# An attention and ternary feed-forward block on one core: what VectorE and TensorE each do to prepare the ternary weights, the bias column of the query-key product, and the orders of all engines

## What was changed

The step that adds the bf16 weight to `diff` moves from a second matmul per tile to a seventh step of `quantise`. W_q^T b_k becomes column 256 of the product A, with b_k copied behind the key weights; b_q·b_k is formed on VectorE and summed over the partitions by one matmul. The load order and every engine's list are new.

```diff
-RATIO_STEPS = 6
+RATIO_STEPS = 7
-        bqr = sb("bqr", [P, 2, P])
+        bqk = sb("bqk", [P, 2])
+        wqbk = sb("wqbk", [P, DC])
-        wqkv = sb("wqkv", [P, 3, 2, D], scope=attention)
+        wqkv = sb("wqkv", [P, 3, 2, D + 2], scope=attention)
 # sync: loads in order
-            load_x(0)            # both halves
-            wmod 0:2D; wqkv 0:2 (one transfer); wout; wqkv 2; wmod 2D:3D
-            load_x(1)
-            load_w(0), load_w(1), wmod 3D:6D, load_w(2) ... load_w(5)
+            load_x(0, 0), load_x(0, 1), load_x(1, 0)
+            load_modulation(0)   # wmod 0:2D
+            load_w(0)
+            load_modulation(1)   # wmod 2D:3D
+            load_query_key()     # two transfers
+            load_out(), load_value()
+            load_w(1), load_w(2), load_w(3), load_x(1, 1)
+            load_w(4), load_modulation(2), load_w(5)
 # vector
             def bias_columns():
                 dve.wait_ge(s_cols, 1)
-                dve.tensor_copy(bqr[:, :, :], cols[:, 0, :, 2:3].to_broadcast([P, 2, P])).then_inc(s_bqr, 1)
+                dve.tensor_copy(wqkv[:, 1, :, D:D + 1], cols[:, 0, :, 3:4]).then_inc(s_bk, 1)
+                link(dve.tensor_tensor(bqk[:, 0:1], cols[:, 0, 0, 2:3], cols[:, 0, 0, 3:4], ALU.mult))
+                dve.scalar_tensor_tensor(bqk[:, 1:2], cols[:, 0, 1, 2:3], cols[:, 0, 1, 3:4], bqk[:, 0:1],
+                                         ALU.mult, ALU.add).then_inc(s_bqr, 1)
 # queries_lo: after Alo
+                dve.tensor_copy(wqbk[:, dc:dc + 1], ps[:, D:D + 1]).then_inc(s_A, 1)
 # quantise, last steps
+                elif step == 6:
+                    ins = dve.tensor_tensor(diff[:, k % NDIFF, :], diff[:, k % NDIFF, :], wq[:, c, :], ALU.subtract)
                 else:
-                    ins = dve.tensor_tensor(diff[:, k % NDIFF, :], diff[:, k % NDIFF, :], wq[:, c, :], ALU.subtract)
+                    ins = dve.tensor_tensor(diff[:, k % NDIFF, :], diff[:, k % NDIFF, :], wq[:, c, :], ALU.add)
 # tensor
             def query_key(dc):
-                    ins = pe.matmul(ps[:, 0:D], wqkv[:, 0, j, dc * P:(dc + 1) * P],
-                                    wqkv[:, 1, j, :], start=(j == 0), stop=(j == 1))
+                    ins = pe.matmul(ps[:, 0:D + 1], wqkv[:, 0, j, dc * P:(dc + 1) * P],
+                                    wqkv[:, 1, j, 0:D + 1], start=(j == 0), stop=(j == 1))
             def vectors():
-                for dc in range(DC):
-                    for j in range(2):
-                        pe.matmul(ps[:, dc:dc + 1], wqkv[:, 0, j, dc * P:(dc + 1) * P],
-                                  cols[:, 0, j, 3:4], start=(j == 0), stop=(j == 1))
-                for j in range(2):
-                    pe.matmul(ps[:, DC:DC + 1], bqr[:, j, :], cols[:, 0, j, 3:4], start=(j == 0), stop=(j == 1))
+                pe.matmul(ps[:, DC:DC + 1], ones[:, :], bqk[:, 1:2], start=True, stop=True)
             def w_t(k, half):
-                    pe.matmul(dst, wq[:, c, cols_t], identb[:, :], start=True, stop=False)
-                    ins = pe.matmul(dst, diff[:, k % NDIFF, cols_t], identb[:, :], start=False, stop=True)
+                    ins = pe.matmul(dst, diff[:, k % NDIFF, cols_t], identb[:, :], start=True, stop=True)
 # tensor: list of calls up to the first q_keys
-            warm(5); columns(); warm(5)
-            modulation("modA"); wo_t(); modulation_t("modAT"); modulation("modG"); warm(2)
-            z_t("zT", 0, 0); modulation_t("modGT"); query_key(0); value_weights(); z_t("zT", 0, 1)
-            key_bias(); query_key(1); gate_rows(); vectors(); q_keys(0, 1, 0)
+            warm(5); warm(3); columns(); warm(2); warm(2); warm(2)
+            modulation("modA"); warm(2); modulation_t("modAT"); z_t("zT", 0, 0); z_t("zT", 0, 1)
+            modulation("modG"); modulation_t("modGT"); query_key(0); wo_t(); query_key(1)
+            vectors(); value_weights(); q_keys(0, 0, 0); key_bias(); gate_rows(); q_keys(0, 1, 0)
 # vector: the steps of quantise(0, ...) and their neighbours near the start
-            modulation_rows(1); stats_of(2); modulation(1); stats_of(3); gate(GA); normalise(2); diagonals()
-            input_hi(0, 0); queries_lo(0); quantise(0, SUMS); value_weights_lo(); input_hi(0, 1)
+            stats_of(2); modulation(0); modulation_rows(1); quantise(0, SUMS); modulation(1)
+            input_hi(0, 0); quantise(0, 0); gate(GA); quantise(0, 1); diagonals(); quantise(0, 2)
+            queries_lo(0); quantise(0, 3); queries_lo(1); input_hi(0, 1)
...
```

More of the change, by code:

```diff
@@ L210, in build @@
         s_bqr = sem("s_bqr")
+        s_bk = sem("s_bk")
+        s_Alo = sem("s_Alo")
         s_mv = sem("s_mv")
@@ L313, in _, with load_x, load_modulation, load_query_key @@
             out_v = out_d.rearrange("b (p i) d -> b p (i d)", p=P)
[L315 to L319, removed]
+            def load_x(b, half):
+                i = TB // 2 * half
+                sp.dma_start(x[:, b * TB + i:b * TB + i + 2, :].rearrange("p i d -> p (i d)"),
+                             x_v[b, :, i * D:(i + 2) * D]).then_inc(d_x[2 * b + half], 16)
+            def load_modulation(part):
+                a, z_ = ((0, 2), (2, 3), (3, 6))[part]
+                sp.dma_start(wmod[:, :, a * D:z_ * D], wmod_v[:, :, a * D:z_ * D])                  .then_inc((d_modA, d_modG, d_modB)[part], 16)
+            def load_query_key():
+                for m in (1, 0):
+                    sp.dma_start(wqkv[:, m, :, 0:D], wqkv_v[:, m, :, :]).then_inc(d_wqk, 16)
+            def load_value():
+                sp.dma_start(wqkv[:, 2, :, 0:D], wqkv_v[:, 2, :, :]).then_inc(d_wv, 16)
+            def load_out():
+                sp.dma_start(wout[:, :, :], wout_d.rearrange("(o p) d -> p o d", p=P)).then_inc(d_wout, 16)
             def load_w(k):
@@ L334, in broadcast, with spread_bias, spread_gate, store @@
                              dram.rearrange("r p -> (r p)").partition_broadcast(P)).then_inc(landed, 16)
-            load_x(0)
[L337 to L341, removed]
-            load_x(1)
[L343 to L350, removed]
+            def spread_bias():
+                broadcast(gcb, s_gcb, gcb_d, d_gcbs, gcbB, d_gcb)
+            def spread_gate():
+                broadcast(gbc, s_gbc, gb_d, d_gbs, gbB, d_gb)
+            def store(n):
                 sp.wait_ge(s_out, n + 2)
@@ L354, in _ @@
                              x[:, n:n + 2, :].rearrange("p i d -> p (i d)")).then_inc(d_out, 16)
+            load_x(0, 0)
+            load_x(0, 1)
+            load_x(1, 0)
+            load_modulation(0)
+            load_w(0)
+            load_modulation(1)
+            load_query_key()
+            load_out()
+            load_value()
+            load_w(1)
+            load_w(2)
+            load_w(3)
+            load_x(1, 1)
+            load_w(4)
+            load_modulation(2)
+            load_w(5)
+            spread_bias()
+            spread_gate()
+            store(0)
+            store(2)
+            store(4)
+            store(6)
             sp.wait_ge(d_out, 16 * NT // 2)
@@ L418, in _ @@
             rstd_of(1)
+            input_lo(0, 0)
+            input_lo(0, 1)
             rstd_of(2)
             rstd_of(3)
[L421 to L422 removed]
+            values_lo(0)
             input_lo(1, 0)
[L424 removed]
+            input_lo(1, 1)
+            add_bias(0)
             values_lo(1)
[L426 removed]
             values_lo(2)
             values_lo(3)
[L429 removed]
             add_bias(1)
             values_lo(4)
+            values_lo(5)
             add_bias(2)
[L433 removed]
             add_bias(3)
[L435 to L436 removed]
             add_bias(4)
             add_bias(5)
+            values_lo(6)
+            add_bias(6)
+            inverse_deviation2(0)
+            inverse_deviation2(1)
             values_lo(7)
[L440 removed]
             inverse_deviation2(2)
[L442 removed]
             inverse_deviation2(3)
[L444 removed]
             input_lo(2, 0)
             input_lo(2, 1)
+            add_bias(7)
             inverse_deviation2(4)
@@ L470, in _, with load_rows @@
         def _(act):
-            act.dma_start(rows[0:2, :], c_d).then_inc(d_rows, 16)
-            act.dma_start(rows[2:5, :], bqkv_d.rearrange("(r d) -> r d", r=3)).then_inc(d_rows, 16)
-            act.dma_start(rows[5:6, :], bout_d.rearrange("(r d) -> r d", r=1)).then_inc(d_rows, 16)
+            def load_rows():
+                act.dma_start(rows[0:2, :], c_d).then_inc(d_rows, 16)
+                act.dma_start(rows[2:5, :], bqkv_d.rearrange("(r d) -> r d", r=3)).then_inc(d_rows, 16)
+                act.dma_start(rows[5:6, :], bout_d.rearrange("(r d) -> r d", r=1)).then_inc(d_rows, 16)
             def exp_c():
@@ L595, in product_hi @@
                 act.activation(ghi[b][:, c * CT + t, :], ps[:, :], ACT.Copy).then_inc(s_ghi, 1)
+            load_rows()
             exp_c()
+            cast(0)
+            input_chunk("zT", 0, 0)
+            input_chunk("zT", 0, 1)
             wo_copy()
```

(350 more changed lines are left out.)

118 lines of the change are left out of this document (34 added, 84 removed), and 30 rows, old and new, of the table _ORDER.

## What the kernel has to compute

```python
h = _layernorm(x) * (1 + ca) + sa
x = x + ga * attention(h)          # q, k, v = h @ w_qkv.T + b_qkv; softmax(q k^T / 16) v; @ w_out.T + b_out
h = _layernorm(x) * (1 + cb) + sb
# feed-forward, hidden width 1024; w_gate_up is 2048x256, w_proj is 256x1024
w = w_fp32.astype(bf16);  w_g = w.reshape(-1, 64)
scale = clip(mean(abs(w_g)), 1e-8);  q = clip(round(w_g / scale), -1, 1)
w_hat = (q * scale)
wq = w + (w_hat - w)               # in bf16, so both roundings count
g = silu(gate) * up;  g = g * rsqrt(mean(g * g) + eps)
x = x + gb * (g @ wq_proj.T)
```

## The kernel as it stood

| what | value |
|---|---|
| median of three runs | 124.72 us |
| profiled execution, its own time / its span | 125.4 us / 123.6 us |
| busy: PE, DVE, ACT, POOL | 113.8 (92%), 97.3 (79%), 77.7 (63%), 53.7 us (43%) |
| 20 to 70 us: PE busy, DVE busy (sum of six stretches) | 49.05, 45.82 us of 50 |
| 100 to 124 us: PE busy, DVE busy | 20.21, 12.72 us |
| granted TensorE clock, mean | 0.996 |
| chain that ended last, largest shares | PE 58%, issue 12%, DVE 12%, DMA 5% |

### Profiler output for the unedited kernel

The page is one execution under the profiler, slowest core; times in us unless marked ns, Lnnn a source line. Parts: engine busy times, 40 slices in busy tenths (PEclk is TensorE's granted clock), DMA queues, the critical chain, the costliest instruction groups (busy, mean ns, idle before and its releaser), DMA issues.

```text
span 123.6 us, 2357 instructions
## 1 busy us (share of the span) xinstructions
PE 113.8 (92%) x766; PEld 98.8 (80%) x766; DVE 97.3 (79%) x246; ACT 77.7 (63%) x192; POOL 53.7 (43%) x73
## 2 busy tenths in 40 slices
PE   6597999999999969999999999994999999999980
PEld 6465998878898968989999777882778779999980
DVE  0553899969999589999997999999988648367532
ACT  3001478695999729897779989792799399400000
POOL 5330355051622095955419235873443448662000
PEclk9999999999999999999999999999999999999998
DMA  3899997000010200000000000000000000022222
GB/s 126 246 364 407 406 411 219 37 0 0 1 8 0 85 0 0 5 0 0 5 0 5 0 0 0 0 3 0 0 0 5 1 0 0 3 87 85 88 85 85
DMA packets 4888, 8.55 MB, mean 69 GB/s; under 512 B 1414, under 2 KB 1932, under 8 KB 4876
## 3 DMA queue, kind: packets, MB, share of 16 engines
q1 hardware_dynamic: 4864, 8.39, 19.0%
q10 hardware_dynamic: 12, 0.01, 0.1%
HBM read 7.35 MB, written 1.05 MB: 68 GB/s over the span
## 4 chain that ended last, share of the span: by engine, by line
PE 58%; issue 12%; DVE 12%; DMA 5%; ACT 4%; SPq 3%; POOL 3%; DVEq 0%; POOLq 0%
PE bank L1318 14%; PE bank L1377 13%; PE bank L1397 12%; DMA wmod<-in_L_wmod 5%; DVE bank L953 3%; PE bank L1270 2%; PE bank L1212 2%; PE bank L1224 2%; PE bank L1364 2%; PE bank L1240 1%; ACT hhi L497 1%; PE bank L1365 1%; PE bank L1344 1%; PE bank L1288 1%; PE bank L1386 1%
## 5 line engine op out<-in xcount | busy, mean ns | idle before, releaser
L1377 PE MATMUL bank<-hhi,wguT 128*128 128x512 f32 x64 | 26.1, 408 | 2.0 <-DVE hlo L814 1.8
L414 POOL TENSOR_TENSOR acc<-acc,sq 128x512 f32<-128x512 f32 x14 | 19.1, 1362 | 15.1 <-ACT sq L589 14.8
L1377 PE MATMUL bank<-hlo,wguT 128*128 128x512 f32 x64 | 25.2, 394 | 0.0
L1377 PEld LDWEIGHTS bank<-hhi,wguT 128*128 128x128 f32 x64 | 12.0, 188 | 5.5 <-issue 2.2
L1397 PE MATMUL bank<-wprT,ghi 128*128 128x256 f32 x64 | 15.5, 284 | 0.0
L1397 PE MATMUL bank<-wprT,glo 128*128 128x256 f32 x64 | 15.5, 283 | 0.0
L1377 PEld LDWEIGHTS bank<-hlo,wguT 128*128 128x128 f32 x64 | 12.0, 188 | 2.4
L953 DVE TENSOR_TENSOR bank<-bank,sg 128x512 f32<-128x512 f32 x16 | 10.8, 689 | 3.1 <-PE bank L1377 2.5
L959 DVE TENSOR_TENSOR glo<-bank,ghi 128x512 fp32r<-128x512 f32 x16 | 10.6, 682 | 3.1 <-ACT ghi L595 3.1
L408 POOL TENSOR_TENSOR hlo<-h,hhi 128x512 fp32r<-128x512 f32 x6 | 7.7, 1287 | 11.6 <-ACT hhi L497 9.2
L589 ACT ACTIVATE sq<-bank 128x512 f32<-128x512 f32 x14 | 8.7, 625 | 6.0 <-DVE bank L953 6.0
(11 more groups left out here) (139 smaller groups left out, 304.5 us busy)
## 6 DMA issues: line engine op xcount, KB each, us to landing
raw<-in_L_ffn_w_gate_up SPq DMA_DIRECT2D x4, 512.0 KB, 8.8
x<-in_L_attn_hidden_states SPq DMA_DIRECT2D x4, 256.0 KB, 5.3
raw<-in_L_ffn_w_proj SPq DMA_DIRECT2D x2, 512.0 KB, 4.7
out<-x SPq DMA_DIRECT2D x4, 256.0 KB, 2.0
wmod<-in_L_wmod SPq DMA_DIRECT2D x1, 768.0 KB, 9.3
wmod<-in_L_wmod SPq DMA_DIRECT2D x1, 512.0 KB, 6.1
wqkv<-in_L_attn_w_qkv SPq DMA_DIRECT2D x1, 512.0 KB, 6.8
wout<-in_L_attn_w_out SPq DMA_DIRECT2D x1, 256.0 KB, 6.9
```

Of the source, the lines that this page charges most:

```text
L414: pool.tensor_tensor(acc[:, b, :], acc[:, b, :], sq[:, u % NSQ, :], ALU.add).then_inc(s_acc, 1)
L1377: ins = pe.matmul(ps[:, :], wguT[:, c + (0 if name == "gate" else PR_CHUNKS), dc, t, :], half[:, dc, b, :], start=(dc == 0 and h == 0), st ...
```

## Timing with the edit

Change in run time: -0.65%.

The changed kernel takes 123.34 us (median of 20 runs, 122.56 to 123.91); the kernel before takes 125.16 us in 20 runs of the same comparison (123.16 to 127.75). The ratio is 0.9935 with a 95% interval of 0.9907 to 0.9964: about 0.8 us less. The ratio is nearer to 1 than the two medians are because it leaves out the slower runs of before, above 125.0 us; the eight that remain have a mean of 123.94 us. The profiled execution of the changed kernel took 123.14 us with a span of 121.3 us; that of before took 125.4 us, more than the median, so the difference of the two spans (2.3 us) overstates the gain.

The account below looks back on a forecast made before the run. The prediction took TensorE and VectorE as nearly full together from 20 to 100 us, with TensorE giving up about 4.0 us of its path. Sum: 124.7 - 4.0 + 1.0 = 121.7 us, range 118.0 to 126.0.

Parts of the forecast that it names:

- TensorE gives up 2.7 to 2.9 us by 48 fewer transposes: Between 20 and 100 us, where TensorE is full, 48 transposes at 0.06 us each leave its stream: 2.7 to 2.9 us.
- VectorE gets 5.2 us, 3 us find room before 20 us, and 1.0 us is lost: Six 128x1024 bf16 adds on VectorE, 5.2 us: 3 us fit ahead of 20 us, the other 2 us are charged 1.0 us.
- a price of 867 ns for one subtraction: Each new 128x1024 bf16 add on VectorE was priced like the existing subtraction, 867 ns, giving 5.2 us for six.
- The room of 7 us: VectorE's free time between 20 and 100 us, about 7 us in those 80 us, against about 3 us for TensorE.
- The twelve bias matmuls bring 1.1 us: The small matmuls of W_q b_k and b_q b_k, 0.79 + 0.45 us on the chain, go for about 0.1 us put back.
- The start counts as zero: Up to the gate columns at 11.23 us: similar load place, query-key weights 1 MB later, less ahead of first q_keys; zero.
- The strongest way to the slow side, VectorE as the true limit: VectorE limits from 20 to 85 us, all 5.2 us return, later weights add 1.5 us: about 127.4 us; over 2% slower, 0.17.

## Review

### Why the prediction missed: the gain was a quarter of what was forecast

Forecast were 121.7 us, 3.0 us below the 124.7 us that the sum started from; measured were 123.34 us, by the ratio 0.9935 (0.9907 to 0.9964) about 0.8 us below the kernel before. The direction held, the size did not.

**What the time was made of.** The main cause is that VectorE, not TensorE, sets the pace in the stretches where the change acts, and that the new work on VectorE reads two operands from SBUF while GpSimd is reading there too. Doing the adds of the last two ternary chunks by a second matmul again, and nothing else, gave 120.92 us, 2.4 us less, with more work on TensorE. Shrinking GpSimd's accumulations to one column, with VectorE's work unchanged, gave 118.93 us, 4.4 us less; five VectorE operations that had run beside them were together 4.4 us shorter then.

**TensorE gives up 2.7 to 2.9 us by 48 fewer transposes: right.** With no final add in either kernel, one matmul a tile took 121.28 us and two took 123.85 us: 2.57 us. The price came from the step of 0.06 us in the chain of waits and not from the matmul's latency of 220 ns, and that was the right row.

**VectorE gets 5.2 us, 3 us find room before 20 us, and 1.0 us is lost: this step failed.** The adds took 6.1 us. VectorE did take 2.4 us more work ahead of 20 us, and the adds of the first four chunks cost nothing visible. But the six adds cost 2.06 us (121.28 us without them, 123.34 us with them), and the cost sits in the last two. These took 3.44 us instead of 1.3 us between 94.9 and 98.3 us, and TensorE was idle for 2.4 us. The row was read as a price of 867 ns for one subtraction, but that was the mean of five of about 0.69 us and one of 1.765 us: the long one was contention, visible in the kernel before. The room of 7 us was a sum over 80 us too; behind 90 us the orders put three of these operations in a row, where four accumulations run. From the release of the second hidden input to the end, the kernel with the adds took 39.2 us and the kernel without them 36.6 us, so the late adds cost 2.65 us there. Ahead of it the kernel with the adds was 0.95 us earlier, because without them a normalisation fell beside an accumulation and took 1.30 us instead of 0.40 us. The forecast had no such term; that it helps the changed kernel is luck of the timing.

**The twelve bias matmuls bring 1.1 us: this step failed too, and by more.** With them put back the kernel took 122.55 us, 0.8 us less than with the new column. The intervals of the two ratios to before (0.9830 to 0.9944 and 0.9907 to 0.9964) overlap, so it is surer that nothing was gained than that 0.8 us was lost. Why nothing was gained is in the traces: the first product of values began at 23.3 us with the column and without it, though with it TensorE had twelve matmuls less ahead of that. TensorE waited 0.82 us instead for a high half that VectorE makes behind the early steps of chunk 0, in a stretch where VectorE is busy for 7.90 of 8 us (12 to 20 us). The 1.1 us were read from the kernel before, where TensorE came last; in the new order VectorE did. The new way also gave VectorE a subtraction with both operands in SBUF, 1.25 us beside a GpSimd operation instead of 0.15 us. Without it TensorE was 0.5 us ahead from 24 us on, lost that by 36 us to other operations held beside GpSimd, and was 0.4 us ahead at the end by a third such place at 50 us. So the traces show that held VectorE operations decide it, but not that the subtraction alone makes the 0.8 us; that stays open.

**The start counts as zero: not confirmed.** The first product of values began at 23.3 us instead of 25.0 us in the two traces, 0.44 us of it because a group of transposes now stands behind. What the orders alone bring was not run. An estimate that takes the parts as additive: new orders with the new bias column and the old ternary step took 123.85 us; less the 0.8 us of that column this is 123.05 us, 0.9 us under the 123.94 us of before. It is no surer than the 0.8 us that it uses.

**The strongest way to the slow side, VectorE as the true limit, was real, but only with the old orders.** With the old orders and the same exchange of matmuls for adds the kernel took 130.45 us (ratio 1.0528, 1.0394 to 1.0662): TensorE waited 2.5 and 1.7 us for VectorE, and the granted clock was 0.67 and 0.73 in two stretches of 4 us there. With the new orders the same exchange gained 0.5 us. At most 1.4 us of the slow time, an estimate, belong to a low clock near the start that the adds did not cause.

In sum: 2.57 us saved by transposes and 2.06 us given back by adds leave 0.5 us; the bias column loses 0.8 us, and by the estimate above the orders bring 0.9 us. That is the 0.6 us between 123.94 and 123.34 us; it comes out even because the 0.9 us are what was left over, and so it is no check. Against the forecast the adds cost 1.1 us more, the column missed by 1.9 us, the transposes by 0.1 to 0.3 us, and the orders, counted as zero, made up for 0.9 us.

### What to carry to other kernels

When a step moves from TensorE to a VectorE that is busy for 9 of 10 us, ask in which stretch each copy of it lands and what GpSimd does there, instead of taking one sum of free time. Four of six moved adds were free here, and two cost about as much as the whole move saved; the best kernel of this set that computes the same result moved only the four (120.92 us). Ask for minimum, median and maximum before a mean is used as a price; a maximum 1.1 us above the median was the sign. A saving on TensorE counts only where TensorE comes last: ask whom it will wait for once it is early. Where GpSimd runs long operations, VectorE operations that read one of two operands from PSUM kept their time here (0.67 and 0.15 us); moving an operation in between GpSimd's instead was not run.

### What the runs showed of the hardware that was not expected

- The loss beside GpSimd did not depend on the size of VectorE's operation: 128x1024 bf16 went from 0.68 to 1.76 us and 128x4 from 0.15 to 1.25 us. Each lost about what the GpSimd operation beside it had left: the 128x4 one began at 18.64 us, GpSimd's subtraction ran from 18.60 to 19.87 us, and the 128x4 one ended at 19.89 us. GpSimd lost as well: its four accumulations took 6.12 us where four alone take 4 x 1.30 = 5.2 us.
- Operations with a single tensor operand in SBUF were held too: in the changed kernel a VectorE operation of four elements a partition (the floor of the gate, 0.17 us in the kernel before) took 1.20 us at 13.5 us, beside a GpSimd subtraction that began at 13.4 us, and a normalisation of 128x256 took 1.30 us instead of 0.40 us in the kernel without adds.
- With the old orders and the adds, TensorE was idle for 1.2 us from 64 to 68 us and for 2.1 us from 88 to 92 us; it was granted 0.67 from 68 to 72 us and 0.73 from 88 to 92 us. Idle time alone does not tell it: the changed kernel was idle for 2.4 us from 95 to 99 us and the kernel before for 1.7 us from 84 to 88 us, both at 1.00. At the low clock matmuls of 512 columns came 0.375 us apart (12 in 4.50 us) instead of 0.26 us (12 in 3.10 us in the kernel before).
- Single traces start up to 1 us apart: the modulation's first columns landed at 7.7 us in one kernel and at 8.6 us in another with the same loads. A step worth less than that is read from many runs, not from two traces.
